# Attention: exponentials times values as four quarters of the queries in four column groups

## The diff under test

A key tile's product is now four matmuls of 256 queries each, not two of 512. Each writes 32 output partitions that begin at 0, 32, 64 or 96 of the same bank, and takes 32 columns of `vs` as weights: the tile's nine and the 23 behind them, of which the results are not used. The product's accumulator is one bank per head, alternating between two, in place of two banks for every head. The four matmuls follow one another; the maxima unit that stood between the two halves now follows them. VectorE copies 128 partitions by 256 elements in place of 9 by 1024. A head's result is stored with four transfers of 9 rows by 256 queries, context and sums into one tensor, and the output stage reads its parts from there.

```diff
-        vs = [m.sb(f"vs{s}", [P, QT * VW]) for s in range(2)]
+        vs = [m.sb(f"vs{s}", [P, QT * VW + 32 - VW]) for s in range(2)]
-        out = m.sb("out", [VW, 2, 2, GRP])
+        out = m.sb("out", [P, 2, QUART])
-        O = m.ps("O", [P, 2, GRP])
+        O = [m.ps(f"O{k}") for k in range(2)]
...
-                    eng.dma_start(ctx_dram[bass.ds(n, 1)].rearrange("o d t -> (o d) t"), out[0:AD, s].rearrange("p a t -> p (a t)")).then_inc(stored[s], 16)
-                    eng.dma_start(sum_dram[bass.ds(n, 1)], out[AD:VW, s].rearrange("p a t -> p (a t)")).then_inc(stored[s], 16)
+                    for c in range(4):
+                        dst = ctx_dram[bass.ds(n, 1), :, c * QUART:(c + 1) * QUART].rearrange("o d t -> (o d) t")
+                        eng.dma_start(dst, out[32 * c:32 * c + VW, s]).then_inc(stored[s], 16)
...
-                            if again:
-                                eng.wait_ge(*b_dve.did(n - 1, "out"))
-                        for half in range(2):
-                            if half:
-                                step(t * STEPS + 2)
-                            last = nc.tensor.matmul(O[0:VW, half], vs[s][:, t * VW:(t + 1) * VW], pt[:, t % 2, half * GRP:(half + 1) * GRP],
+                            if again2:
+                                eng.wait_ge(*b_dve.did(n - 2, "out"))
+                        for c in range(4):
+                            last = nc.tensor.matmul(O[s][32 * c:32 * c + 32, 0:QUART], vs[s][:, t * VW:t * VW + 32], pt[:, t % 2, c * QUART:(c + 1) * QUART],
                                                     start=(t == 0), stop=(t == QT - 1))
                         last.then_inc(*b_pe.does(f"v{t}"))
+                        step(t * STEPS + 2)
...
-                    nc.vector.tensor_copy(out[:, s], O[0:VW]).then_inc(*b_dve.does("out"))
+                    nc.vector.tensor_copy(out[:, s], O[s][:, 0:QUART]).then_inc(*b_dve.does("out"))
```

More of the change, by code:

```diff
@@ L1169 @@
 VW = AD + 1
+QUART = SEQ // 4
 def attn_project(nc, name, XN, Vh, q_dram, k_dram, w, wv, cos, sin):
@@ L1274, in _, with attn_heads @@
                 eng.wait_ge(stored, GROUPS * 8 * 16)
-def attn_heads(nc, name, Vh, ctx_dram, sum_dram, q_dram, k_dram, eye16):
+def attn_heads(nc, name, Vh, ctx_dram, q_dram, k_dram, eye16):
     BANKS = 2
@@ L1337, in _ @@
             def _(eng):
-                eng.wait_ge(ready, 6)
+                eng.wait_ge(ready, 8)
                 def load(n, s):
@@ L1362, in _ @@
                 for s in range(2):
-                    eng.wait_ge(stored[s], AN // 2 * 32)
+                    eng.wait_ge(stored[s], AN // 2 * 64)
             @block.gpsimd
@@ L1368, in _ @@
                 fills = [(t[lo:hi, :], x) for s in range(2) for t, lo, hi, x in ((qs[s], 64, P, 0.0), (ks[s], 64, SHIFT, 0.0), (ks[s], SHIFT, P, 1.0))]
+                fills += [(vs[s][:, QT * VW:], 0.0) for s in range(2)]
                 for n, (rows, x) in enumerate(fills):
@@ L1376, in values @@
                         eng.wait_ge(*b_pe.did(n - 2, f"v{QT - 1}"))
-                    nc.gpsimd.tensor_copy(vs[s][:], Vh[:, bass.ds(n * (QT * VW), QT * VW)]).then_inc(*pool.does("v"))
+                    nc.gpsimd.tensor_copy(vs[s][:, 0:QT * VW], Vh[:, bass.ds(n * (QT * VW), QT * VW)]).then_inc(*pool.does("v"))
                 tiles(eng, AN, 2, values)
@@ L1498, in weights, with attn_output @@
                     if again2:
-                        eng.wait_ge(stored[s], (n - s) * 16)
-                    nc.vector.tensor_copy(out[:, s], O[0:VW]).then_inc(*b_dve.does("out"))
+                        eng.wait_ge(stored[s], (n - s) * 32)
+                    nc.vector.tensor_copy(out[:, s], O[s][:, 0:QUART]).then_inc(*b_dve.does("out"))
                 run(eng, maxima, weights)
-def attn_output(nc, name, ctx_dram, sum_dram, rec_dram, XT, w_out, head_rows):
+def attn_output(nc, name, ctx_dram, rec_dram, XT, w_out, head_rows):
     with ExitStack() as stack:
@@ L1518, in _ @@
             def _(eng):
-                eng.dma_start(total[:], sum_dram.rearrange(by_row, a=2)).then_inc(sums_in, 16)
+                eng.dma_start(total[:], ctx_dram[:, AD].rearrange("n (a t) -> n a t", a=2)).then_inc(sums_in, 16)
                 for b in range(BATCH):
-                    eng.dma_start(ctx[:, b * SEQ:(b + 1) * SEQ], ctx_dram[b * AH:(b + 1) * AH].rearrange("h d t -> (h d) t")).then_inc(ctx_in, 16)
+                    eng.dma_start(ctx[:, b * SEQ:(b + 1) * SEQ], ctx_dram[b * AH:(b + 1) * AH, 0:AD]).then_inc(ctx_in, 16)
                 eng.wait_ge(inverted, 1)
@@ L2818, in layer1 @@
             k_dram = nc.dram_tensor("attn_k", [AN, 5, AD, SEQ], BF16).ap()
-            ctx_dram = nc.dram_tensor("attn_ctx", [AN, AD, SEQ], F32).ap()
-            sum_dram, rec_dram = (nc.dram_tensor(n, [AN, SEQ], F32).ap() for n in ("attn_sums", "attn_inverses"))
+            ctx_dram = nc.dram_tensor("attn_ctx", [AN, VW, SEQ], F32).ap()
+            rec_dram = nc.dram_tensor("attn_inverses", [AN, SEQ], F32).ap()
             weights = begin_load(nc, "l1_load", attention, [(w[k][:], a[f"rope_w{k}"]) for k in range(4)] + [
@@ L2828, in layer1 @@
             attn_project(nc, "l1p_", XN, Vh, q_dram, k_dram, w, wv, cos, sin)
-            attn_heads(nc, "l1h_", Vh, ctx_dram, sum_dram, q_dram, k_dram, c["eye16"])
-            attn_output(nc, "l1o_", ctx_dram, sum_dram, rec_dram, XT, w_out, head_rows)
+            attn_heads(nc, "l1h_", Vh, ctx_dram, q_dram, k_dram, c["eye16"])
+            attn_output(nc, "l1o_", ctx_dram, rec_dram, XT, w_out, head_rows)
             finish_load(nc, experts)
```

## What the kernel has to compute

```python
scores = jnp.einsum('bhqd,bhkd->bhqk', q, k) / math.sqrt(HEAD_DIM)
attn = jax.nn.softmax(scores, axis=-1)
ctx = jnp.einsum('bhqk,bhkd->bhqd', attn, v)
ctx = ctx.transpose(0, 2, 1, 3).reshape(B, L, D_MODEL)
return jnp.einsum('bld,ed->ble', ctx, W_O)
```

## Where the time went without the edit

| what | value |
|---|---|
| median of 3 runs | 6380.48 us (6380.46 to 6383.3) |
| profiled execution, its span | 6373.1 us |
| first and last start of the product `O` (weight load) | 2530.4 and 4093.2 us |
| TensorE matmul busy, whole span | 5100.8 us (80%) |
| window 3000 to 3500 us: matmul, VectorE, ScalarE busy | 478.70, 265.00, 186.01 us |
| granted TensorE clock, same window | 1.00 |
| granted TensorE clock, window 4000 to 4400 (matmul busy 353.55 us) | 0.85 |

### Profiler output for the unedited kernel

The page is one execution under the profiler, slowest core; times in us unless marked ns, Lnnn a source line. Parts: engine busy times, 40 slices in busy tenths (PEclk is TensorE's granted clock), DMA queues, the critical chain, the costliest instruction groups (busy, mean ns, idle before and its releaser), DMA issues. The chain is left out here.

```text
span 6373.1 us, 86017 instructions
## 1 busy us (share of the span) xinstructions
PE 5100.8 (80%) x25843; PEld 3025.0 (47%) x25843; DVE 3096.2 (49%) x6165; ACT 2177.1 (34%) x3399; POOL 1894.4 (30%) x1796
## 2 busy tenths in 40 slices
PE   5999999999999856999999999899972221663996
PEld 2888888888888532111111111166640011551342
DVE  4555555555555564555555555321137660224662
ACT  4444444443444314333333333233332210222114
POOL 1666666666666214000000000000004317444000
PEclk7999999999999977999999999889985556995997
DMA  1000000000000002000000000000000002661000
GB/s 39 1 1 1 1 1 1 1 1 1 1 1 1 1 13 85 15 13 15 13 15 13 15 13 15 25 1 0 0 3 0 0 14 58 188 178 43 0 0 17
DMA packets 139988, 127.96 MB, mean 20 GB/s; under 512 B 24648, under 2 KB 123505, under 8 KB 139249
## 3 DMA queue, kind: packets, MB, share of 16 engines
q1 hardware_dynamic: 127488, 105.66, 5.8%
q0 software_dynamic: 8192, 12.63, 1.0%
q10 hardware_dynamic: 4080, 6.31, 0.3%
HBM read 100.84 MB, written 23.69 MB: 20 GB/s over the span
## 5 line engine op out<-in xcount | busy, mean ns | idle before, releaser
L1414 PE MATMUL l1h_O<-l1h_pt,l1h_vs 128*9 128x512 f32 x2048 | 1007.6, 594 | 26.6 <-ACT l1h_pt L1466 26.6
L1476 DVE TENSOR_REDUCE l1h_mx<-l1h_first 128x1 f32<-128x512 f32 x1024 | 690.0, 689 | 488.0 <-PE l1h_first L1391 487.2
L1466 ACT ACTIVATE l1h_pt<-l1h_second 128x1024 f32<-128x1024 f32 x512 | 517.0, 1022 | 978.1 <-PE l1h_second L1424 978.1
L780 POOL TENSOR_TENSOR l0s_Al<-l0s_An,l0e_level 128x512 f32<-128x512 f32 x448 | 576.3, 1304 | 170.0 <-DVE l0s_An L666 122.3
L683 DVE TENSOR_TENSOR l0s_W<-l0s_B,net_eye 128x512 f32<-128x512 f32 x384 | 262.1, 689 | 620.1 <-PE l0s_B L426 620.1
L1377 POOL COPY l1h_vs<-l_Vh 128x72 f32 (+1 forms) x64 | 15.5, 243 | 1526.5 <-PE l1h_O L1414 1526.4
L1391 PE MATMUL l1h_first<-l1h_ks,l1h_qs 72*128 72x512 bf16 x1024 | 399.1, 390 | 21.0 <-DMA l1h_ks<-attn_k 19.5
L426 PEld LDWEIGHTS l0s_B<-l0s_U,l0s_Al 128*128 128x128 f32 x3072 | 372.2, 192 | 80.8 <-issue 80.1
L605 ACT ACTIVATE l0s_U<-l0s_C 128x512 f32<-128x512 f32 x384 | 229.3, 597 | 485.5 <-PE l0s_C L426 485.5
L1391 PEld LDWEIGHTS l1h_first<-l1h_ks,l1h_qs 72*128 72x128 bf16 x1024 | 98.1, 96 | 615.1 <-DVE l1h_mx L1476 495.2
L426 PE MATMUL l0s_B<-l0s_U,l0s_Al 128*128 128x128 f32 x3072 | 374.6, 275 | 0.8 <-DVE l0s_U L683 0.8
(11 more groups left out here) (545 smaller groups left out, 8909.9 us busy)
## 6 DMA issues: line engine op xcount, KB each, us to landing
l2e_w<-in_sparse_w SPq DMA_DIRECT2D x256, 128.0 KB, 2.3
l2e_wo<-in_sparse_wo SPq DMA_DIRECT2D x128, 128.0 KB, 2.9
l1h_qs<-attn_q SPq DMA_DIRECT2D x192, 48.0 KB
l1h_ks<-attn_k SPq DMA_DIRECT2D x192, 48.0 KB
sparse_y<-l2e_y SPq DMA_DIRECT2D x128, 64.0 KB, 1.9
attn_k<-l1p_part SPq DMA_DIRECT2D x40, 128.0 KB, 2.3
attn_q<-l1p_part SPq DMA_DIRECT2D x24, 128.0 KB, 2.3
net_XT<-in_xT SPq DMA_DIRECT2D x1, 2048.0 KB
```

The lines of the kernel that those rows point to most:

```text
L780: nc.gpsimd.tensor_tensor(Al[l % 2][:, hs[j], :], An[s][:, hs[j], :], over_heads(masks["level"][:, l * P:(l + 1) * P], 4), ALU.mult).then_ ...
L1414: last = nc.tensor.matmul(O[0:VW, half], vs[s][:, t * VW:(t + 1) * VW], pt[:, t % 2, half * GRP:(half + 1) * GRP], start=(t == 0), stop=(t ...
L1466: nc.scalar.activation(pt[:, t % 2].rearrange("p (a b) -> p a b", a=2), second[t % 2][:], ACT.Exp, scale=float(AD) ** -0.5).then_inc(*b_ac ...
L1476: nc.vector.tensor_reduce(mx[:, u // 2, u % 2:u % 2 + 1], first[u % BANKS][:], AX, ALU.max).then_inc(*a_dve.does(f"m{u}"))
```

## Timing with the edit

Run time went down by 7.8%.

The changed kernel takes 5884.99 us (median of 4 runs, 5882.3 to 5888.65) against 6380.66 us before: a ratio of 0.9222, 95% interval 0.9209 to 0.9235, or 496 us less.

The account below looks back on a forecast made before the run. TensorE was taken as the limit, VectorE as next: 13.8 plus 4.8 us make 18.6 us a head against 24.5, over 64 heads 378 us less, minus 28 us for the clock, giving 6030 us, between 5930 and 6300.

Parts of the forecast that it names:

- four groups overlap for fp32: Product of exponentials and values on TensorE: four column groups run side by side, inferred from row matmuls seen overlapping a product.
- the product's size: TensorE's product per key tile in the attention stage: 0.8 us expected, against 1.97 before and 0.49 for four-fold overlap.
- 13.8 us from a head's first maximum to its last: VectorE's stretch in a head: 16 maxima of 0.69 us, 11.0 us, plus some waiting behind products, 13.8 us.
- What comes next: Attention stage, once TensorE's product shrinks: VectorE is the next limit, its 16 maxima taking 11.0 us a head.
- The end of a head: From a head's last maximum to the next head's first: 6.4 us before, about 4.8 us after, small steps and row copies staying.
- the forecast 1.17 us: TensorE's product in each key tile: time removed by four groups; over 512 tiles 600 us, were it all on the path.
- The clock: Granted clock falls below 1.00 when TensorE waits more; 28 us taken off the gain.
- The sum: Time of a head in the attention stage: 13.8 and 4.8 us, together 18.6 us against 24.5 before.
- The other side: TensorE's product: no fp32 overlap, 1.97 us a tile stays, four added weight loads cost 184 us, 6565 us; slower: chance 0.11.

## Looking back

### Why the prediction was right in direction and too cautious in size

**The main cause, shown.** The product of exponentials and values ran in one column group of TensorE; in four groups its passes run side by side. With the new order, the wide weights and the stores kept, one, two and four groups took 6551, 6086 and 5885 us, and a key tile's product held TensorE (from its first matmul to the next other one) for 1.83, 0.98 and 0.57 us. So the overlap is worth some 666 us beside the new order, and 6393 - 6001 = 392 us beside the old one. The copy of a head's result shrinks along with it, from 1.21 to 0.42 us; even were all of that on the path, it would be 0.8 x 64 = 51 us.

That four groups overlap for fp32 was forecast, from three bf16 row matmuls that ran beside a product on other partitions. This was right. The Trainium skill, "TensorEngine Tiling (Array Packing)", section "Key Properties", says that tiles operate independently and that a change of tiling mode drains the engine. The times of the three runs agree with the first; a drain is not seen by itself, but an estimate from the times of one and two groups is that beyond the passes of its fullest group each piece holds TensorE for about 0.13 us (0.98 - 2 x 0.425, with a pass of 512 queries at (1.83 - 0.98)/2 = 0.425 us).

**The step that failed: the product's size.** I expected 0.8 us a tile in place of the 0.49 of a four-fold overlap, because an fp32 matmul is two passes on its own group. The passes of one group do not hold up the others: eight over four groups hold TensorE no longer (0.57 us; 0.64 us as busy time, the measure in which it was 1.97) than four over two (0.56 us). Only the passes in one group count.

**The step that failed most: 13.8 us from a head's first maximum to its last.** VectorE comes next, I said, with 16 maxima of 0.69 us and 2.8 us of waiting behind products. In a head at the full clock the stretch is 11.6 us (2804.79 to 2816.40), only 0.6 above 16 x 0.69 = 11.0. The product is shorter than I took it, and it is one piece, which I had not counted: with the maxima unit put back between its halves a tile takes 2.41 us in place of 2.06, the kernel 6001 us, and the stretch is back at 13.2 us. So 1.6 of the 2.2 us that I had too much go with the place of that unit, which I passed over as a detail. It is worth 116 us with four groups and costs 157 us with one. With one group TensorE is the limit: the last maximum of a head comes later, TensorE idles 1.69 us in place of 0.60 before the row matmuls, and the granted clock falls from 1.00 to 0.94; some 0.9 of the 2.45 us a head remain where the clock stays full.

**What comes next was named rightly.** VectorE limits the tiles with three maxima: with the maxima over half the keys, 0.42 in place of 0.69 us each, a tile takes 1.80 us in place of 2.06 and the kernel 5791 us. Of these 94 us some 54 are heads that are shorter at the full clock; most of the rest goes with a granted clock of 1.00 in place of 0.94.

**The end of a head** was forecast at 4.8 us between the last maximum and the next head's first, and is 4.4 and 4.5 in two heads at the full clock (2816.40 to 2820.78, 2800.29 to 2804.79). Of the 6.4 us before, two products each shorter by the forecast 1.17 us would have left 4.1, so the 4.8 held a reserve. **The clock** was forecast to cost 28 us, which was not worked out from any row; that it came close is luck. Heads take 16.60 us on the mean and 16.0 and 16.1 in those two at the full clock, so it costs about 0.5 to 0.6 us a head, 32 to 38 us. The sum was 18.6 us a head; 16.0 to 16.1 were needed. 2.5 x 64 = 160 us too much, less the 4 to 10 us that the clock cost more, are about the miss of 145 us.

**The other side** that was feared, no overlap and four more weight loads a tile at 6565 us, did not come. With one group and the new order the kernel did take 6551 us, but by the order and the clock, not by the loads: there a tile has no more loads than before, and with the order put back the wider loads, the copy and the stores cost 15 us together.

**No part of it:** the second accumulator bank. With one bank for all heads the kernel took 5888.7 us.

### What to carry to other kernels

A product with few output rows can be spread over column groups; its time then is that of the passes in the fullest group plus a fixed part for each uninterrupted piece (here about 0.13 us, by the estimate above), so put all groups' work in one piece. When an engine's share shrinks, the place of small work between its pieces must be weighed anew: here the same move of one small matmul a tile cost 157 us without the overlap and gained 116 us with it. Size the stretch behind the limiter from the next engine's own work (here 16 x 0.69 us) and add only waits that the new order of instructions still has.

### What was not expected of the hardware

The clock. At the end of a head TensorE idles 1.69 us before the row matmuls in the changed kernel, and then the product's 13 passes take 1.03 us in one head and 1.88 us in another:

```profile
2801.68 0.44 PE L1400 MATMUL l1h_first<-net_eye,l1h_mp 128*3 128x128 bf16 x5 [1.69 <-DVE l1h_mp L1493]
...
2802.12 1.03 PE L1415 MATMUL l1h_O<-l1h_pt,l1h_vs 128*32 128x256 f32 x13
```

```profile
3001.20 0.44 PE L1400 MATMUL l1h_first<-net_eye,l1h_mp 128*3 128x128 bf16 x5 [1.69 <-DVE l1h_mp L1493]
...
3001.64 1.88 PE L1415 MATMUL l1h_O<-l1h_pt,l1h_vs 128*32 128x256 f32 x13
```

The granted clock over these 13 passes is 1.00 in the first and 0.51 in the second. So they run at 1.2 in place of 2.4 GHz in some heads and not in others, after the same wait. Over 2700 to 3400 us the granted clock is 0.92 to 0.94 in the four kernels that idle 1.69 us there (one, two and four groups with the new order, and one bank), and 1.00 in those that idle 0.62 (the kernel before), 0.60, 1.05 and 1.42 us (the last with the cheaper maxima). That the wait is what lowers it was not tried by itself.

The loads. From 2700 to 3400 us of the kernel before, no wait of TensorE for the next head's keys shows. In the same stretch of the changed kernel it waits for them in 17 heads, 7.3 us in all; with four groups and the old order in 38 heads, 42.0 us; with the cheaper maxima in 45 heads, 32.7 us. The program asks for them only when a head's last scores are done:

```profile
2815.51 0.60 PE L1426 MATMUL l1h_second<-l1h_qs,l1h_ks 99*128 99x512 bf16 x2
...
2820.35 0.39 PE L1394 MATMUL l1h_first<-l1h_ks,l1h_qs 72*128 72x512 bf16 x1 [0.31 <-DMA l1h_ks<-attn_k]
```

From the start of these scores to the next head's first unit 4.84 us pass here, 4.90 with four groups and the old order (3004.72 to 3009.62) and 4.94 with the cheaper maxima (3018.49 to 3023.43). So in such heads the loads, not TensorE or VectorE, set when the next head begins. Asking for them earlier was not tried.
